# A graph layer on one core: the output bias and the column numbers in PSUM, all turned rows through one PSUM bank

### What does this kernel compute?

```
neigh = segment_sum(x[src], dst, 6250)
rst   = (1 + eps) * x + neigh
h     = max(rst @ W1 + b1, 0)          # W1: 512 x 1024
h     = h @ W2 + b2                    # W2: 1024 x 512
out   = layernorm(x + (h + x))         # over the 512 features, no scale or shift
```

### What was edited?

1. The bank of `hturned` becomes `b2p`. ScalarE copies `b2b` into it once, behind `rst_hi(0)`; `double_x` reads it there. The other use of `hturned`, 104 columns while the shared edges are found, goes to the same bank under its new name.
2. The last 128 columns of the bank `tables` become `columns`, a copy of `iota_row` that VectorE makes once, ahead of the one-hots of tile 2. From then on the one-hots read it there; those of tiles 0 and 1 and the shared ones read `iota_row` as before. TensorE waits for the one-hots of tile T+1 before it writes the window transposes of T+2 into the same bank.
3. Both halves of `hidden_T` go through `turned`. Half 1 waits for `h_lo` of half 0. On TensorE `hidden_T` of half 0 moves in front of its share of layer 1 (the move changes tile's order for batch 1 alone); on VectorE `h_lo` of half 0 moves in front of `add_bias` of half 1.

```diff
         tables = pb("tables", [P, D])
+        columns = tables[:, D - P:D]
         turned = pb("turned", [P, TC, P])
         hp = [pb(f"hp{i}", [P, D]) for i in range(HALVES)]
         y = pb("y", [P, D])
-        hturned = pb("hturned", [P, TC, P])
-        turned_of_half = (hturned, turned)
+        b2p = pb("b2p", [P, D])
...
 # ScalarE, h_hi
-                act.activation(hT[0][:, n * TC:(n + 1) * TC, :], turned_of_half[n][:, :, 0:TN],
+                act.activation(hT[0][:, n * TC:(n + 1) * TC, :], turned[:, :, 0:TN],
                                ACT.Relu).then_inc(s_hhi, 1)
...
 # ScalarE, tile 1
                     rst_hi(0)
+                    act.wait_ge(s_b2, 16)
+                    act.wait_ge(s_edge_shared, 1)
+                    act.activation(b2p[:, :], b2b[:, :], ACT.Copy).then_inc(s_b2p, 1)
...
 # VectorE
-            def one_hot(i, slot, q, signal):
+            def one_hot(i, slot, q, signal, row=iota_row):
...
-                                  iota_row[:, q * QN:(q + 1) * QN].unsqueeze(1).to_broadcast(shape),
+                                  row[:, q * QN:(q + 1) * QN].unsqueeze(1).to_broadcast(shape),
...
             def one_hots(T, i, slot, first=False):
                 dve.wait_ge(s_place, T + 1)
+                if type(T) is int and T == 2:
+                    dve.tensor_copy(columns, iota_row[:, :]).then_inc(s_columns, 1)
+                    dve.wait_ge(s_columns, 1)
...
-                    one_hot(i, slot, q, s_onehot)
+                    one_hot(i, slot, q, s_onehot, iota_row if first else columns)
...
-                over(dve.tensor_tensor(jumped, passed, hturned[:, 0, 0:count], ALU.mult))
+                over(dve.tensor_tensor(jumped, passed, b2p[:, 0:count], ALU.mult))
...
-                dve.scalar_tensor_tensor(out=hT[1][:, chunks, :], in0=turned_of_half[n][:, :, 0:TN], scalar=0.0,
+                dve.scalar_tensor_tensor(out=hT[1][:, chunks, :], in0=turned[:, :, 0:TN], scalar=0.0,
...
                 if type(F) is int and F == 0:
-                    dve.wait_ge(s_b2, 16)
+                    dve.wait_ge(s_b2p, 1)
                 dve.scalar_tensor_tensor(out=xt[0:TN, slot, :], in0=xt[0:TN, slot, :], scalar=2.0,
-                                         in1=b2b[0:TN, :], op0=ALU.mult, op1=ALU.add).then_inc(s_double, 1)
+                                         in1=b2p[0:TN, :], op0=ALU.mult, op1=ALU.add).then_inc(s_double, 1)
...
                     window_tables(T + 2, (slot + 2) % 4)
+                    h_lo(T - 1, 0)
                     add_bias(T - 1, 1)
-                    hidden(T - 1)
+                    h_lo(T - 1, 1)
                     make_rst(T, i, slot, lap, False)
...
 # TensorE
-            pe.matmul(hturned[:, 0, 0:count], all_ones[0:1, :], jump, start=True, stop=True).then_inc(s_over_pe, 1)
+            pe.matmul(b2p[:, 0:count], all_ones[0:1, :], jump, start=True, stop=True).then_inc(s_over_pe, 1)
...
             def hidden_T(T, n):
                 pe.wait_ge(s_hb, HALVES * T + n + 1)
-                if not (type(T) is int and T == 0):
-                    pe.wait_ge(s_hlo, HALVES * (T - 1) + n + 1)
+                if n == 1:
+                    pe.wait_ge(s_hlo, HALVES * T + 1)
                 for c in range(TC):
                     j = n * TC + c
-                    mm = pe.transpose(turned_of_half[n][:, c, 0:TN], hb[0:TN, j * P:(j + 1) * P],
+                    mm = pe.transpose(turned[:, c, 0:TN], hb[0:TN, j * P:(j + 1) * P],
...
                     if b == 1:
+                        pe.wait_ge(s_onehot, QUARTERS * (T + 2))
                         window_T(T + 2)
                     elif b == 2:
                         hidden_T(filled, 1)
-                    take(one, L1_SHARE[b])
                     if b == 1:
                         hidden_T(filled, 0)
+                    take(one, L1_SHARE[b])
```

More of the change, by code:

```diff
@@ L208, in build @@
         s_b2 = sem("s_b2")
+        s_b2p = sem("s_b2p")
         s_dst = sem("s_dst")
@@ L245, in build @@
         s_onehot = sem("s_onehot")
+        s_columns = sem("s_columns")
         s_gather = [[sem(f"s_gather{i}_{b}") for b in range(NB)] for i in range(2)]
@@ L979, in norm @@
                 scale_shift(F, f)
-            def hidden(T):
-                for n in range(HALVES):
-                    h_lo(T, n)
             def tile(g, T, slot, lap, i):
@@ L1011, in tile @@
                     window_tables(4, 0)
+                    h_lo(0, 0)
                     add_bias(0, 1)
-                    hidden(0)
+                    h_lo(0, 1)
                     rst_lo(1)
```

### What did one profiled run look like?

One profiled execution on the slowest core, in us unless ns is written; L12 is line 12 of the kernel. 1 busy time (PEld: TensorE's weight loads), 2 busy tenths in 40 slices (PEclk: granted clock), 3 DMA queues, 4 the chain that ended last, 5 costly groups with the idle time before them and its releaser, 6 DMA issues.

```text
span 1058.6 us, 16399 instructions
## 1 busy us (share of the span) xinstructions
PE 984.2 (93%) x5564; PEld 567.5 (54%) x5564; DVE 435.4 (41%) x1041; ACT 170.9 (16%) x312; POOL 782.1 (74%) x819
## 2 busy tenths in 40 slices
PE   1469999999999999999999999999999999999997
PEld 1116565555555555555555555555565555555555
DVE  4533434334334344344334334334333433433433
ACT  1112111111111111111111111111111111111111
POOL 7777777777777777777777777777777777777770
PEclk9979999999999999999999999999999999999999
DMA  6897777877877778777777877877877777777771
GB/s 206 284 296 229 233 236 229 244 233 230 247 227 229 244 225 237 237 226 231 237 228 231 246 230 223 247 230 229 244 234 228 239 237 229 236 242 228 229 228 38
DMA packets 86011, 244.41 MB, mean 231 GB/s; under 512 B 17300, under 2 KB 20341, under 8 KB 85984
## 3 DMA queue, kind: packets, MB, share of 16 engines
q0 software_dynamic: 64544, 210.95, 67.3%
q1 hardware_dynamic: 21310, 32.97, 9.5%
q10 hardware_dynamic: 130, 0.13, 0.0%
HBM read 230.37 MB, written 13.62 MB: 230 GB/s over the span
## 4 chain that ended last, share of the span: by engine, by line
POOL 60%; issue 21%; PE 15%; DMA 2%; DVE 1%; POOLq 1%; ACT 0%; SPq 0%; DVEq 0%
POOL raw L465 59%; PE hp L1162 5%; PE y L1178 4%; PE acc L1197 4%; DMA win<-in_dst_dram 1%; DMA raw<-in_x_dram,idx 1%; PE turned L1148 0%; POOL shared L513 0%; POOL pair_shared L491 0%; PE turned L1138 0%; PE hturned L1148 0%; PE y L1301 0%; PE hp L1301 0%; POOLq L289 0%; PE tables L1076 0%
## 5 line engine op out<-in xcount | busy, mean ns | idle before, releaser
L465 POOL DMA_INDIRECT raw<-in_x_dram,idx x800 | 770.1, 963 | 245.7 <-issue 240.2
L1197 PE MATMUL acc<-raw,onehot 128*32 128x512 f32 x2200 | 303.2, 611 | 34.8 <-DMA raw<-in_x_dram,idx 32.3
L1178 PE MATMUL y<-w_hi,hT_hi 128*125 128x512 f32 x392 | 163.3, 417 | 0.0
L1162 PE MATMUL hp<-w_hi,rstT_lo 128*125 128x512 f32 x400 | 163.1, 408 | 0.0
L1162 PE MATMUL hp<-w_hi,rstT_hi 128*125 128x512 f32 x400 | 162.5, 406 | 0.0
L1178 PE MATMUL y<-w_lo,hT_hi 128*125 128x512 f32 x392 | 158.4, 404 | 0.0
L1162 PE MATMUL hp<-w_lo,rstT_hi 128*125 128x512 f32 x400 | 157.5, 394 | 0.0
L1178 PE MATMUL y<-w_hi,hT_lo 128*125 128x512 f32 x392 | 155.4, 396 | 0.0
L928 DVE TENSOR_TENSOR late<-hp,b1b 125x512 f32<-125x512 f32 x100 | 69.2, 692 | 180.6 <-PE hp L1162 180.6
L1197 PEld LDWEIGHTS acc<-raw,onehot 128*32 128x32 f32 x2200 | 57.4, 109 | 135.1 <-issue 87.7
L1162 PEld LDWEIGHTS hp<-w_hi,rstT_hi 128*125 128x125 f32 x400 | 74.1, 185 | 57.9 <-issue 41.1
(11 more groups left out here) (134 smaller groups left out, 630.1 us busy)
## 6 DMA issues: line engine op xcount, KB each, us to landing
raw<-in_x_dram,idx POOLq DMA_INDIRECT x800
xt<-in_x_dram SPq DMA_DIRECT2D x50, 224.0 KB
out_dram<-late SPq DMA_DIRECT2D x49, 224.0 KB
late<-in_L_gnn_W_dram SPq DMA_DIRECT2D x7, 512.0 KB, 7.6
xt<-in_x_dram SPq DMA_DIRECT2D x50, 26.0 KB
out_dram<-late SPq DMA_DIRECT2D x49, 26.0 KB
win<-pairs SPq DMA_DIRECT2D x51, 16.0 KB, 3.4
rst<-in_L_gnn_W_dram SPq DMA_DIRECT2D x1, 512.0 KB, 13.9
```

Of the source, the lines that this page charges most:

```text
L465: pool.indirect_dma_start(out=raw[:, i, k, :], out_offset=None, in_=table[:, :], in_offset=bass.IndirectOffsetOnAxis(ap=idx[:, slot, k:k + ...
L1162: mm = pe.matmul(hp[n][0:TN, :], rstT[b][:, c, :], w1[a][:, c, n * D:(n + 1) * D], start=(c == 0 and a + b == 0), stop=(c == TC - 1 and a ...
L1178: mm = pe.matmul(y[0:TN, :], hT[a][:, j, :], w2[b][:, j, :], start=(j == 0 and a + b == 0), stop=(j == HC - 1 and a == 1))
L1197: return pe.matmul(acc[i][q * QN:(q + 1) * QN, :], hot, rows, start=((q, k) == of_q[0]), stop=((q, k) == of_q[-1]))
```

### What were the times without the change?

| | |
|---|---|
| median of 3 runs | 1062.55 us |
| all three | 1057.8, 1062.55, 1066.46 us |
| the profiled execution | 1060.32 us |
| its span, first to last instruction | 1058.6 us |
| mean granted TensorE clock | 0.992 of full |

### What happened to the run time?

Change in run time: -0.79%.

The median is 1053.34 us over 7 runs (1051.66 to 1055.61), against 1061.22 us for the kernel before on the same chip (7 runs, 1057.8 to 1066.46). The ratio is 0.9921, with a 95% interval of 0.9906 to 0.9937: 0.8% faster. A second measurement on another chip gave 0.9943 (0.9927 to 0.996). The profiled execution took 1052.55 us, its span is 1050.8 us against 1058.6.

What follows compares the result with a forecast made beforehand. GpSimd's gather issue bounds the kernel; TensorE waits for it. Terms -8.0 + 0.2 + 0.2 = -7.6 us take the profiled 1060.32 to 1052.7; adding 1.1 for the median gives 1053.8 us, range 1050 to 1060.5.

Steps and rivals of the forecast that it cites:

- GpSimd's pitch sets the end: From tile 5 to the last gather: GpSimd's issue rate, 719 pitches of 1.252 us, sets the end; TensorE waits.
- One sign that I had named: Last chain of the profile: GpSimd's share was to stay as high as before, when gathers made up 60%.
- The long gathers come from VectorE instructions with two SBUF inputs: Gathers from tile 5 on: 30 of 720 are long, all across the doubling or one-hots, which read two SBUF inputs.
- -8.0 us for both, +0.2 for the shared ones: Gathers after tile 5: PSUM operands for doubling and one-hots save 8.0 us; shared one-hots, still SBUF, cost 0.2.
- The start, +0.2 us: Before tile 5, where TensorE leads: the one bank's cost over two tiles, 0 to +0.6 us, taken as +0.2.
- The chain of covers: Start: the b2b and iota_row copies delay queued work, but tile 3's one-hots finish before TensorE's wait; cover 4 us, no cost.
- The one bank, 0 to 0.3 us a tile for TensorE: Hidden transposes through one bank: cost TensorE 0 to 0.3 us a tile, hidden once GpSimd leads.
- Half of the 2.2 us between execution and median: The median shown lay 2.2 us above the profiled execution; half, 1.1 us, was added to the forecast.
- The slower rival: Half 1's transposes: the one bank makes TensorE the bound, deciding from 0.32 us a tile; 1067 us, chance 0.06.
- More gained: Gathers: a median execution has some 10 us of long ones, so time falls to about 1051 us; chance 0.13.
- half: Gathers: broadcast place and PSUM columns still hold the port, or shared one-hots hit gather starts; 1057 to 1058 us, chance 0.08.
- nothing: Gathers: VectorE's traffic stalls them whatever its inputs, or another cause holds; 1060.3 to 1062.5 us, chance 0.11.

Runs made afterwards that it cites:

- g4: Changed kernel with TensorE's old order put back, VectorE keeping the new order, all turned rows through one bank; 1080.66 us, ratio 1.0211 to the kernel before.
- f4: Changed kernel with the old order on both TensorE and VectorE, all turned rows still through one bank; 1057.06 us, ratio 0.9985 to the kernel before.
- e1: Changed kernel with doubling and one-hots both reading SBUF again, one bank and new order kept; 1061.78 us, ratio 1.0037 to the kernel before.
- e3: Changed kernel with only the one-hots reading iota_row in SBUF again, doubling still from PSUM; 1054.72 us, ratio 0.9965 to the kernel before.
- g1: Changed kernel plus one needless VectorE sum a tile with two SBUF inputs (b2b + b2b); 1059.71 us, ratio 1.0009 to the kernel before.
- g2: Changed kernel plus one needless VectorE sum a tile with one PSUM and one SBUF input (b2p + b2b); 1052.32 us, ratio 0.994 to the kernel before.
- g3: Changed kernel plus one needless VectorE copy of b2b a tile, SBUF to SBUF; 1053.63 us, ratio 0.995 to the kernel before.
- f3: Kernel before with only the new order on TensorE and VectorE, its own operands and two banks; 1061.37 us, ratio 1.0037 to the kernel before.
- f1: Kernel before, unchanged, run again for its trace on the chip of f2 and f3; 1058.19 us, ratio 1.0006.
- f2: Changed kernel, unaltered, run again on the same chip as f1; 1051.52 us, ratio 0.9943 to the kernel before.
- e2: Changed kernel with only the doubling reading b2b in SBUF again, one-hots still from PSUM; 1059.44 us, ratio 1.0012 to the kernel before.

### Why was the prediction right?

The forecast of 1053.8 us came out as 1053.34, the one for the profiled execution (1052.7) as 1052.55. The mechanism held. That the numbers agree to half a microsecond is partly luck: the same change was worth 5.9 us on another chip, where the profile of the kernel before has 4.91 us of long gathers and not 7.80. Step by step:

*GpSimd's pitch sets the end.* Right. No run moved the time from tile 5 to the last gather but by long gathers, or, in g4, by making TensorE slower than GpSimd. g4 and f4 are the counter-proof: their gathers are as short as any and their times longer. One sign that I had named did not come: GpSimd's share of the last chain is 48%, not 60%. The chain of the changed kernel leaves TensorE only at the gather of 350.43, that of before at 210.03. It cost nothing: the sum that released the gather at 350.43 ended 0.18 us before it, within the 0.30 us of issue time, and no gather of the changed kernel from tile 5 on starts after more than 0.31 us of idle.

*The long gathers come from VectorE instructions with two SBUF inputs.* Right, and now shown: the operands put back bring them back (e1 to e3), and an added sum makes them or not by one operand's place alone (g1, g2). The Trainium skill, "SBUF — State Buffer", section "Who interferes with whom", has the rule that a VectorE instruction with two SBUF inputs contends with a GpSimd instruction that reads SBUF, and g1 against g2 agrees (7.98 us against 0.05). For one SBUF input it excepts the two-port modes, which the prediction left out; g3's copy, with one input, agrees with the exception. Its inference that tensor_tensor does not hold up descriptor generation does not hold for a gather whose indices lie in SBUF: g1's tensor_tensor held 23 gathers by up to 0.49 us. That it is the reading of the indices that waits is a guess; it was not tried apart.

*-8.0 us for both, +0.2 for the shared ones.* A went down by 7.60 where the two terms give 7.8. L went from 7.80 to 0.06. The shared one-hots cost 0.06 instead of 0.2.

*The start, +0.2 us.* It came out as -0.22, and neither number means much. Over the fourteen profiles the first gather of tile 5 starts between 121.27 (f3) and 125.62 us (g1); with both kernels on one chip it was 122.47 before and 123.91 changed (f1, f2). That the first pair lies so close is luck. It wasn't TensorE's pace either, on which I had put the term: in the changed kernel this gather waits for nothing (0.30 us of issue). The first doubling was to come 0.7 us later and came 0.76 us earlier (69.87 against 70.63), since b2b had landed before 69.16. The chain of covers held: the one-hots of tile 3 ended 5.3 us before TensorE's new wait. The gather beside the cut of weights stayed long (1.80 against 1.99 us).

*The one bank, 0 to 0.3 us a tile for TensorE.* The wrong term, without effect. A tile takes 0.21 us less, in f3 with two banks as well. I had seen both effects, the sum of half 1 getting tighter and the wait for h_lo of half 0 going, and had priced only the first. The sum of half 1 does end only some 0.1 us before its transposes, as worked out. Nothing came of the 0.21 us because GpSimd leads. TensorE had 75.9 us without a matmul instead of 74.4 (span less PE's busy time); I had expected less idle time, not more. The paces say the same: some 46 tiles that are shorter by 0.21 us give 9.7 us more of waiting, and 7.6 us of shorter gathers take most of that back. That the tiles alternate by 0.2 us has stayed, so the wait for h_lo of half 0 was not its cause.

*The step that I missed.* The order shifts the doubling against the gathers. In a kernel with before's operands that alone costs 0.37% (f3, e1). The sum made no term for it and did not need one, since the operands in PSUM make the phase not matter: the change took away L of its own order's phase, 9 to 12 us, not that of before, 5 to 8. Against before the sum came out right because it started from before's L.

*Half of the 2.2 us between execution and median.* Over 7 runs the median of before lay 0.9 us above its profiled execution, that of the changed kernel 0.8: with the later median nearly all of the difference stays, and no part of it needs the gathers. The 1.1 us that I added landed near 0.8 by luck; the halving was not tested.

*The slower rival.* Its place and its turning point were right, though the changed kernel keeps away from it: I put the point at 0.32 us over 19.38, 19.70 us a tile. At a mean of 19.76 (f4) the end is 3.9 us late, at 20.30 (g4) the kernel is 2.1% slower.

*More gained, half, nothing.* More is out: the gain was 7.9 and 5.9 us by the medians, where it asked for 11.5 (1062.55 less 1051). Half and nothing, as far as they said that the inputs' place isn't what counts, are out by L of the changed kernel (0.06 us) and by e1 to e3. On the second chip the gain of 5.9 us is smaller than forecast, though L there is as good as nothing too (0.05 us).

### What carries over to other kernels?

Where GpSimd issues indirect DMAs back to back and sets the pace, list the ones that take longer than the usual length and look at what VectorE has just begun; an operand kept in PSUM, even a constant one, can free the gathers. One long VectorE instruction with two SBUF inputs (0.68 us) did more harm here than four short ones that take longer together (6.11 us in e2 against 2.22 in e3); the same work cut into pieces was not tried. Reordering an engine that doesn't lead can still cost time by moving another's instructions into such meetings: here that cost 4 us, and the operands' move to PSUM made the order harmless.

### What was not expected of the hardware?

The constant A - L: 11 programs agree within 0.5 us in 900 on three chips, and the first chip lies 1.9 us above, 2.6 ns a gather. There the ordinary gather itself is longer: the median is 949 ns in both of its profiles and 946 or 947 in those of the other chips.

A float32 copy from SBUF to SBUF, 512 columns, takes 0.42 us where sums of that size take 0.68, and meets the gather twice: at its start, and again at about 0.5 to 0.8 us, where the copy is held for up to 0.24 us. Every copy that is held there ends as if it had begun 0.78 us into the gather. The sums meet the gather only at its start. The Trainium skill, "VectorE: DVE Perf Modes", section "Mode 2×_2P — use both read ports for one tensor", explains the copy's rate by the use of both read ports. The two meetings agree with what the Trainium skill, "SBUF — State Buffer", section "Who interferes with whom", says: such a copy can take the pair of ports that VectorE shares with GpSimd, and a two-input sum only the pair's read side. Which port is held was not measured.
